# Expert weights split in the first pass and parked in DRAM, and a shorter wait for the FFN's transposition

**Profiler page.** How to read it: one execution, slowest core, us unless ns; L and a number is a source line. 1 busy time by engine, 2 the same in 40 slices (tenths; PEclk the granted TensorE clock), 3 DMA queues, 4 the chain that set the end, 5 groups by cost and what they waited for, 6 DMA issues and landing times.

```text
span 612.8 us, 7075 instructions; the slowest of 8 cores (603.5 to 612.8 us)
## 1 busy us (share of the span) xinstructions
PE 569.2 (93%) x2461; PEld 453.5 (74%) x2461; DVE 425.9 (70%) x803; ACT 350.0 (57%) x513; POOL 164.9 (27%) x170
## 2 busy tenths in 40 slices
PE   3699999999999999999999999999799897599997
PEld 2477788888888888888888888886455475488776
DVE  4366857677687677777866656565887999457766
ACT  4677486476567668648656545523547363244652
POOL 4777900000000000000000000021467447432863
PEclk9989999999999999999999999999799887587887
DMA  8985975995895796697595566406901151000000
GB/s 244 311 223 202 271 245 143 292 279 153 269 286 179 203 310 192 201 285 231 161 295 196 168 195 184 140 2 175 330 27 35 44 163 52 0 0 2 2 1 17
DMA packets 29955, 102.74 MB, mean 168 GB/s; under 512 B 3168, under 2 KB 3936, under 8 KB 29792
## 3 DMA queue, kind: packets, MB, share of 16 engines
q1 hardware_dynamic: 29920, 102.30, 54.6%
HBM read 93.64 MB, written 8.65 MB: 167 GB/s over the span
## 4 chain that ended last, share of the span: by engine, by line
PE 75%; DVE 12%; POOL 6%; ACT 3%; issue 1%; DMA 1%; SPq 0%; DVEq 0%; POOLq 0%; ACTq 0%
PE bank L1189 22%; PE bank L1191 22%; PE bank L1190 22%; PE bank L1365 2%; PE bank L1233 2%; DVE XU L1067 2%; PE bank L1266 2%; ACT hT L527 1%; DMA raw<-adj_tiles_dram 1%; ACT ahi L537 1%; POOL gparts L429 1%; POOL xlo L404 1%; PE bank L1224 1%; DVE rs_y L764 1%; POOL gparts L425 1%
## 5 line engine op out<-in xcount | busy, mean ns | idle before, releaser
L792 DVE TENSOR_TENSOR alo<-raw,ahi 128x1024 fp32r<-128x1024 f32 x128 | 162.0, 1268 | 125.5 <-ACT ahi L537 125.3
L1189 PE MATMUL bank<-ahi,xhi 128*128 128x512 f32 x512 | 204.2, 399 | 17.0 <-DVE alo L792 15.7
L537 ACT ACTIVATE ahi<-raw 128x1024 fp32r<-128x1024 f32 x128 | 134.8, 1058 | 129.1 <-PE bank L1191 102.9
L1190 PE MATMUL bank<-alo,xhi 128*128 128x512 f32 x512 | 201.2, 393 | 0.0
L1191 PE MATMUL bank<-ahi,xlo 128*128 128x512 f32 x512 | 201.0, 393 | 0.0
L1189 PEld LDWEIGHTS bank<-ahi,xhi 128*128 128x128 f32 x512 | 97.3, 190 | 40.0 <-DVE alo L792 17.0
L1190 PEld LDWEIGHTS bank<-alo,xhi 128*128 128x128 f32 x512 | 97.4, 190 | 20.7 <-issue 0.7
L1191 PEld LDWEIGHTS bank<-ahi,xlo 128*128 128x128 f32 x512 | 97.1, 190 | 20.8
L434 POOL TENSOR_SCALAR rs_v<-mv 128x4 f32<-128x4 f32 x7 | 2.5, 357 | 319.6 <-DVE mv L830 319.6
L1365 PE MATMUL bank<-wt,VM 128*128 128x256 f32 x128 | 36.8, 456 | 11.8 <-ACT VM L670 11.8
L1365 PEld LDWEIGHTS bank<-wt,VM 128*128 128x128 f32 x128 | 29.4, 233 | 18.3 <-issue 13.1
(11 more groups left out here) (234 smaller groups left out, 880.2 us busy)
## 6 DMA issues: line engine op xcount, KB each, us to landing
raw<-adj_tiles_dram SPq DMA_DIRECT2D x128, 512.0 KB, 4.5
sens<-adj_tiles_dram SPq DMA_DIRECT2D x16, 512.0 KB, 9.1
sens_dram<-sens SPq DMA_DIRECT2D x16, 512.0 KB, 6.5
wt<-sens_dram SPq DMA_DIRECT2D x8, 1024.0 KB, 13.7
stage<-moe_w_dram SPq DMA_DIRECT2D x16, 256.0 KB, 3.0
XU<-x_dram SPq DMA_DIRECT2D x3, 512.0 KB, 10.7
VM<-x_dram SPq DMA_DIRECT2D x3, 512.0 KB, 12.2
wp<-wpack_dram SPq DMA_DIRECT2D x1, 1024.0 KB, 8.9
```

The lines of the kernel that those rows point to most:

```text
L537: act.activation(ahi[n % R1][:, :], raw[n % A1][:, :], ACT.Copy).then_inc(hi_ready, 1)
L792: dve.tensor_tensor(alo[n % R1][:, :], raw[n % A1][:, :], ahi[n % R1][:, :].bitcast(f32), ALU.subtract).then_inc(lo_ready, 1)
L1189: pe.matmul(dst, whi, mhi, start=start, stop=False)
L1190: pe.matmul(dst, whi, mlo, start=False, stop=False)
```

**Timings so far.**

- median of 3 runs: 611.37 us (610.75 to 617.75)
- profiled execution, its own time: 614.28 us
- profiled span, slowest core (core 6): 612.8 us (cores: 603.5 to 612.8)
- busy: TensorE / VectorE / ScalarE / GpSimd: 93% / 70% / 57% / 27%
- chain that ended last, by engine: PE 75%, DVE 12%, POOL 6%, ACT 3%
- DMA: bytes moved, mean rate: 102.74 MB, 168 GB/s
- one raw adjacency unit, issue to landing: 512 KB, 4.5 us (median of 128)
- one expert weight, issue to landing: 256 KB, 3.0 us (median of 16)

**Task.**

```python
x = x + gnn0(layernorm(x), x2, adj, ...)     # adj @ x and adj @ x2, three small layers each, merged
x = x + ffn(layernorm(x))                    # FFN; only the KEEP best-scored of 4096 tokens get it
x = x + gnn1(layernorm(x), adj, W, B)        # sensitivity(adj) @ (z @ W + B)
x = x + moe(layernorm(x), ...):
    gate_scores = einsum('bsd,ed->bse', x, Wg) + bg
    topk_scores, topk_idx = top_k(gate_scores, 2); combine = softmax over those two
    for e in range(8):
        h = relu(x @ W1[e].T + b1[e])        # 128 -> 512
        y = h @ W2[e].T + b2[e]              # 512 -> 128
        out = out + combine[..., e:e+1] * y
```

**Patch.** The 16 expert weights are loaded, split by GpSimd and stored to DRAM as high and low parts during chunks 1 to 7 of the first pass, two or three a chunk, through two staging buffers. After the first pass eight DMAs for W1 and eight for W2 fetch the finished parts. Apart from that, the wait of the FFN's transpositions and of the merge for the layer norm's output (`z1_ready`) becomes a wait for VectorE's read of the merge's bank (`merge_read`).

```diff
+    PARTS = {1: (0, 1, 2), 2: (3, 4), 3: (5, 6), 4: (7, 8), 5: (9, 10), 6: (11, 12, 13), 7: (14, 15)}
+    EG = 2
+    PARTS_IN_AT, PARTS_OUT_AT = {7: 0, 8: 1, 11: 2}, {10: 0, 12: 1, 14: 2}
...
+            def load_raw_weights(i):
+                if i >= 2:
+                    sp.wait_ge(wlo_ready, i - 1)
+                src = moe_w1_in[:, i, :] if i < E else moe_w2_in[:, i - E, :]
+                sp.dma_start(stage[i % 2][:, :], src).then_inc(stage_in[i % 2], 16)
+
+            def store_parts(i):
+                sp.wait_ge(wlo_ready, i + 1)
+                m = slice((i % E) * HB * P, (i % E + 1) * HB * P)
+                sp.dma_start(parts_dram[0, i // E, :, m], phi[i % 2][:, :].bitcast(f32)).then_inc(parts_stored[i % 2], 16)
+                sp.dma_start(parts_dram[1, i // E, :, m], plo[i % 2][:, :].bitcast(f32)).then_inc(parts_stored[i % 2], 16)
...
+                    if c and p in PARTS_IN_AT and PARTS_IN_AT[p] < len(PARTS[c]):
+                        load_raw_weights(PARTS[c][PARTS_IN_AT[p]])
+                    if c and p in PARTS_OUT_AT and PARTS_OUT_AT[p] < len(PARTS[c]):
+                        store_parts(PARTS[c][PARTS_OUT_AT[p]])
...
-            for i in range(2 * E):
-                if i >= NST:
-                    sp.wait_ge(wlo_ready, i - NST + 1)
-                src = moe_w1_in[:, i, :] if i < E else moe_w2_in[:, i - E, :]
-                sp.dma_start(stage[i % NST][:, :], src).then_inc(stage_in[i % NST], 16)
-                if i == NST - 1:
-                    for u in range(WTL):
-                        load_weights(u)
-                if i == E + NST - 1:
-                    sp.wait_ge(down_done, HB * NC)
-                    for u in range(WTL, NC):
-                        load_weights(u)
+            for u in range(WTL):
+                load_weights(u)
+            for slot in range(2):
+                sp.wait_ge(parts_stored[slot], 16 * 2 * E)
+            for q in range(E // EG):
+                load_parts(w1hi, w1lo, 0, q, w1_in)
+            sp.wait_ge(down_done, HB * NC)
+            for u in range(WTL, NC):
+                load_weights(u)
+            for q in range(E // EG):
+                load_parts(w2hi, w2lo, 1, q, w2_in)
...
             def split_weights(i):
-                hi, lo = (w1hi[:, i, :], w1lo[:, i, :]) if i < E else ...
-                src = stage[i % NST][:, :]
-                pool.wait_ge(stage_in[i % NST], 16 * (i // NST + 1))
+                hi, lo, src = phi[i % 2][:, :], plo[i % 2][:, :], stage[i % 2][:, :]
+                pool.wait_ge(stage_in[i % 2], 16 * (i // 2 + 1))
+                if i >= 2:
+                    pool.wait_ge(parts_stored[i % 2], 32 * (i // 2))
                 pool.tensor_tensor(hi, src, zero, ALU.add).then_inc(whi_ready, 1)
                 pool.wait_ge(whi_ready, i + 1)
                 pool.tensor_tensor(lo, src, hi.bitcast(f32), ALU.subtract).then_inc(wlo_ready, 1)
+
+            for c in range(1, NC):
+                for i in PARTS[c]:
+                    split_weights(i)
+                scale(c)
...
                 if f >= 2:
                     with_ffn(f - 2)
-                split_weights(f)
...
-            for i in range(NC, 2 * E):
-                if i == E:
-                    pool.wait_ge(down_done, HB * NC)
-                if i == E + 3:
-                    place_ones()
-                split_weights(i)
+            place_ones()
...
             def residual(c):
                 own.wait()
                 dve.wait_ge(merge_done, c)
-                own.link(dve.tensor_tensor(x3[:, :, :], bank[4]..., XU[:, tiles(c - 1), :], ALU.add))
+                dve.tensor_tensor(x3[:, :, :], bank[4]..., XU[:, tiles(c - 1), :], ALU.add).then_inc(merge_read, 1)
+                dve.wait_ge(merge_read, c)
...
             def merge(c, branches):
                 if c > 1:
-                    pe.wait_ge(z1_ready, CT * (c - 1))
+                    pe.wait_ge(merge_read, c - 1)
...
             def ffn_turn(f):
                 pe.wait_ge(yT_ready, f + 1)
-                pe.wait_ge(z1_ready, CT * NC)
+                pe.wait_ge(merge_read, NC)
```

More of the change, by code:

```diff
@@ L21, in link, with build_program @@
         self.wait()
-def build_program(nc, adj_tiles, x_in, x2_in, wpack_in, rows_in, moe_w1_in, moe_w2_in, sens_dram, out, cols, first_cols, rows):
+def build_program(nc, adj_tiles, x_in, x2_in, wpack_in, rows_in, moe_w1_in, moe_w2_in, sens_dram, parts_dram, out, cols, first_cols, rows):
     f32, f32r, bf16 = mybir.dt.float32, mybir.dt.float32r, mybir.dt.bfloat16
@@ L54, in build_program @@
     NS = len(SENS)
-    NST = 4
+    PARTS = {1: (0, 1, 2), 2: (3, 4), 3: (5, 6), 4: (7, 8), 5: (9, 10), 6: (11, 12, 13), 7: (14, 15)}
+    EG = 2
+    PARTS_IN_AT, PARTS_OUT_AT = {7: 0, 8: 1, 11: 2}, {10: 0, 12: 1, 14: 2}
     COUNT_FROM, COUNT_STEP = 16, 4
@@ L161, in build_program @@
         xlo = [sb1(f"xlo{b}", [P, T, D], f32r) for b in range(2)]
+        stage = [sb1(f"stage{s}", [P, HB * P]) for s in range(2)]
+        phi = [sb1(f"phi{s}", [P, HB * P], f32r) for s in range(2)]
+        plo = [sb1(f"plo{s}", [P, HB * P], f32r) for s in range(2)]
         sens = [sb1(f"sens{s}", [P, U1 * CW]) for s in range(SB)]
@@ L195, in build_program @@
         cTs = sb("cTs", [2 * E, CW], f32r)
-        stage = [sb(f"stage{s}", [P, HB * P]) for s in range(NST)]
         w2hi = sb("w2hi", [P, E, HB, D], f32r)
@@ L244, in build_program @@
         wt_in = [sem(f"wt_in{u}") for u in range(NC)]
-        stage_in = [sem(f"stage_in{s}") for s in range(NST)]
+        stage_in, parts_stored = [sem(f"stage_in{s}") for s in range(2)], [sem(f"parts_stored{s}") for s in range(2)]
+        w1_in, w2_in = [sem(f"w1_in{q}") for q in range(E // EG)], [sem(f"w2_in{q}") for q in range(E // EG)]
         stored = sem("stored")
@@ L255, in build_program @@
         ax1_done, ax_evac, lay_done, m_ready = sem("ax1_done"), sem("ax_evac"), sem("lay_done"), sem("m_ready")
-        merge_done, z1_ready, zT_done, zT_ready = sem("merge_done"), sem("z1_ready"), sem("zT_done"), sem("zT_ready")
+        merge_done, merge_read, z1_ready, zT_done, zT_ready = sem("merge_done"), sem("merge_read"), sem("z1_ready"), sem("zT_done"), sem("zT_ready")
         u_ready, w_ready = sem("u_ready"), sem("w_ready")
@@ L346, in load_weights, with load_parts @@
                              sens_dram[U1 * u:U1 * u + U1, :, :].rearrange("a p f -> p a f")).then_inc(wt_in[u], 16)
-            for i in range(2 * E):
-                if i >= NST:
-                    sp.wait_ge(wlo_ready, i - NST + 1)
-                src = moe_w1_in[:, i, :] if i < E else moe_w2_in[:, i - E, :]
-                sp.dma_start(stage[i % NST][:, :], src).then_inc(stage_in[i % NST], 16)
-                if i == NST - 1:
-                    for u in range(WTL):
-                        load_weights(u)
-                if i == E + NST - 1:
-                    sp.wait_ge(down_done, HB * NC)
-                    for u in range(WTL, NC):
-                        load_weights(u)
+            def load_parts(whi, wlo, w, q, arrived):
+                m = slice(q * EG * HB * P, (q + 1) * EG * HB * P)
+                for half, dst in ((0, whi), (1, wlo)):
+                    sp.dma_start(dst[:, q * EG:(q + 1) * EG].rearrange("p e f -> p (e f)").bitcast(f32) if w == 0 else
+                                 dst[:, q * EG:(q + 1) * EG].rearrange("p e k d -> p (e k d)").bitcast(f32), parts_dram[half, w, :, m]).then_inc(arrived[q], 16)
+            for u in range(WTL):
[9 more added lines that the diff above has]
+                load_parts(w2hi, w2lo, 1, q, w2_in)
             sp.wait_ge(out_ready, 1)
@@ L450, in with_ffn @@
                 pool.tensor_tensor(xa(f)[:, :, :], XU[:, f * CT:(f + 1) * CT, :], VM[:, f * CT:(f + 1) * CT, :], ALU.add).then_inc(xa_ready, 1)
-            for c in range(1, NC):
-                scale(c)
             def split_weights(i):
-                hi, lo = (w1hi[:, i, :], w1lo[:, i, :]) if i < E else (w2hi[:, i - E, :, :].rearrange("p k d -> p (k d)"),
-                                                                       w2lo[:, i - E, :, :].rearrange("p k d -> p (k d)"))
-                src = stage[i % NST][:, :]
-                pool.wait_ge(stage_in[i % NST], 16 * (i // NST + 1))
+                hi, lo, src = phi[i % 2][:, :], plo[i % 2][:, :], stage[i % 2][:, :]
+                pool.wait_ge(stage_in[i % 2], 16 * (i // 2 + 1))
+                if i >= 2:
+                    pool.wait_ge(parts_stored[i % 2], 32 * (i // 2))
                 pool.tensor_tensor(hi, src, zero, ALU.add).then_inc(whi_ready, 1)
@@ L821, in residual @@
                 dve.wait_ge(merge_done, c)
-                own.link(dve.tensor_tensor(x3[:, :, :], bank[4][:, :].rearrange("p (t d) -> p t d", t=CT), XU[:, tiles(c - 1), :], ALU.add))
+                dve.tensor_tensor(x3[:, :, :], bank[4][:, :].rearrange("p (t d) -> p t d", t=CT), XU[:, tiles(c - 1), :], ALU.add).then_inc(merge_read, 1)
```

(8 more changed lines are left out.)

**Predicted.** TensorE was taken to bound the first pass, VectorE's small steps and TensorE's FFN the stretch from 427 to 528 us. Gains of about 23 us, less 3 for TensorE and 2 for the first pass, gave 593 us, range 584 to 603.

**Outcome.** Change in run time: -4.2%.

The kernel after takes 588.13 us, the kernel before, timed with it, 614.56 us (medians of four executions each; the median of 611.37 us, known before the change, is that of the first three of them); the ratio is 0.9576, with a 95% interval of 0.9517 to 0.9635. Executions in which one die ran at a visibly lower granted TensorE clock (619.32 us after the change, and 608.78 to 641.14 us in the experiments) are left out of all ratios.

What follows compares the result with a forecast made beforehand.

Steps and rivals of the forecast that it cites:

- the blocked steps ahead of the FFN: Ahead of the FFN: four VectorE steps held up by splits lose about 3.5 us; counted within a joint 6 us.
- the transposition's shorter wait: Before the FFN: removes a 3.61 us wait, with some 2.4 us of matmuls at lowered clock; within the joint 6 us.
- the splits beside the rank computation: After the first pass: moving the splits beside the rank computation and the first norm gives 3 us.
- The last four tiles: In the selection: four tiles take 4.00 us beside splits, fourteen take 3.75 without; 2.9 us gained.
- tiles 16 to 27: In the selection: about 2.5 us gained on these tiles once the splits are gone.
- the two late norms: Late norms: about 7 us gained, as their steps swell, 1.13 against 0.16 us.
- TensorE as the new limit in the neighbour sums: Neighbour sums: TensorE becomes the limit there; 3 us taken off the gain.
- Clock: From 515 to 527 us TensorE mostly idles; it follows the faster VectorE and regains about 2 us of clock.
- First pass, minus 2 us: First pass: 37 us of blocking and 12 MB more in the DMA queues cost 2 us.
- the strongest way to the other side: First pass: stores waiting for splits delay raw loads; TensorE stalls some 3 us in each of seven chunks; 615 us.
- VectorE's idle quarter: First pass: VectorE is busy 73 of 100 us, so 37 us of blocking fit into its idle time.

**Why the prediction was right, and where its steps were off.**

The main cause, as forecast: VectorE's small steps stand still while GpSimd runs a split. Before the change a VectorE step on 4 columns that started 0.05 us behind a split's instruction took 1.24 us and ended with it; with GpSimd idle such a step takes 0.16 us. Putting 16 pairs of such instructions back into the kernel after, at their old places in GpSimd's order, on a spare tile, with nothing reading them and no transfer added, took it from 588.1 to 610.7 us, 0.998 of the kernel before. Only the last eight pairs, placed behind all of GpSimd's own FFN work, cost 12.1 us in the selection (24.0 to 36.1 us) and brought 601.6 us. So it is neither the weights' transfers nor GpSimd's order, but the standstill itself.

The Trainium skill, "SBUF — State Buffer", section "SBUF: two separate sides", has the rule: VectorE and GpSimd share a port pair under an exclusive lock; a VectorE instruction with two SBUF inputs and a GpSimd instruction that reads SBUF compete for it, and while one holds it for a whole instruction, "the other fully blocks". The traces agree: 1.24 us beside an instruction of 1.27 us, both ending within 0.02 us.

Step by step, the numbers being those of the slowest cores where nothing else is said. The stages are: up to the start of the last chunk's residual (VectorE's add behind the last merge), from there to the first selected tile, the selection up to the end of its last tile, and from there to the last copy.

- **Up to the first selected tile.** Forecast: 6 us for the blocked steps ahead of the FFN together with the transposition's shorter wait, and 3 for the splits beside the rank computation. Measured: 62.2 to 51.9 us, 10.3 less. The size holds; the share given to the wait is the step that failed. The forecast took the 3.61 us of TensorE's idle time as something that the shorter wait removes. With the old wait put back the kernel took 583.5 and 585.3 us, no more than with the new one: without splits the layer norm ends 3.6 us sooner after the residual and is there when TensorE comes. With the shorter wait alone the old kernel gained 0.36% (0.17 to 0.56%), for TensorE then waited 5.66 us at the first count of the selection, for the same VectorE. An idle gap on TensorE that VectorE ends goes only when VectorE is faster; letting TensorE start earlier moved the gap to the next place where the two meet.
- **The selection.** Forecast: 2.9, 2.5 and 7 us, in all 12.4. Measured: 38.5 to 24.0 us, 14.5 less. The last four tiles went from 4.00 to 1.15 us as forecast; tiles 16 to 27 gave 2.9 us (forecast 2.5) and the two late norms 8.8 (forecast 7), so the term that was too small is that of the norms, which were estimated and not counted step by step.
- **TensorE as the new limit in the neighbour sums, minus 3 us.** It didn't show. TensorE had done all the neighbour sums that it could and stood idle for 1.01 us when it began the rest, 0.8 us after the last selected tile (511.4 to 512.2 us); 48 matmuls were left then, as many as before the change. From there on it was busy 12.82 of 13 us.
- **Clock, plus 2 us.** About right. From the last selected tile to the end it is 82.5 us before and 72.3 after on the slowest cores, 10.2 less, but most of that belongs to this one execution of the kernel before, in which cores 4 to 7 ran at a mean clock of 0.94. On its cores 0 to 3 the same stage takes 73.9 to 76.7 us, so that 1 to 4 us come back. Before, TensorE was busy 8.6 of 20 us around the end of the selection at a mean granted clock of 0.65; after, it was busy nearly all the time at 1.00. With the splits left in place and only the wait shortened the stage took 74.1 to 76.7 us, and with the eight late pairs put back 73.9 to 76.8.
- **First pass, minus 2 us.** Too small. In the five runs with all sixteen weights split there, the last residual starts 2.3 to 5.1 us later on the mean of the cores (4.2 in the kernel after, and 9.8 on its slowest core). The reason that the forecast had named as the strongest way to the other side, that stores which wait for a split hold up the raw loads behind them, isn't it: with the stores issued later SyncE waited 0.8 us for splits, not 34.5, and the time was 588.4 us. What shows in the traces is the standstill once more. "VectorE's idle quarter" is a mean over the stage, but TensorE waits for one of VectorE's steps at once: the low part of the small layers' outputs, 0.68 to 0.69 us before the change and up to 1.79 beside a split. TensorE waited for it 0 to 0.7 us on a core before and 0.2 to 5.8 us after; behind the longest of these waits (2.51 us) its granted clock was 0.51 for 6.7 us. With only two of the sixteen weights split there it waited 0.5 to 3.5 us on seven cores, nearly all of it beside those two weights' splits. That run took 584.1 us, which is not clear of the noise: two executions with all sixteen took 583.5 and 585.3. How much the longer landing of the raw units (median 4.5 to 6.2 us) adds, by making the steps ahead late, was not parted.

The measured 588.1 us lies 5 us under the forecast 593: the 3 us deducted for TensorE didn't come about, and the stages up to the end of the selection gave 3.4 us more. Against that stands what the first pass cost beyond its 2 us, 0.3 to 3.1, and the clock's share is known to some 2 us only. That the number came out this close is in part luck, since the errors are of both signs.

**What to carry to other kernels.**

Count an instruction of GpSimd that reads SBUF as time of VectorE as well wherever VectorE runs a chain of small steps: a 1.05 to 1.3 us instruction turns a 0.16 us step into one of its own length. Move such work to a stage where VectorE is only needed by throughput and TensorE is the limit: here 16 pairs of such instructions cost 22.6 us when they were repeated behind the first pass, and the same number delayed the end of the first pass by 2.3 to 5.1 us when they were moved into it. Even there, look for single steps of VectorE that TensorE waits for at once, and keep the work away from them (this wasn't tried here). And before shortening a wait, look whether the engine that ends it also ends the next one.

**What the runs showed of the hardware that had not been expected.**

Not every VectorE instruction beside one of GpSimd's stands still. In the kernel before, a reduction and the statistics ran beside a split at their usual lengths (0.66 us, and 0.28 us for each of the four), and the comparison ahead, which started 0.01 us before the split, took its usual 0.66 us too. The same comparison took 1.45 us in an earlier round, where a split had started 0.11 us before it:

```profile
446.83 1.04 POOL L460 TENSOR_TENSOR w1hi<-stage,cp 128x512 fp32r<-128x512 f32 x1
...
446.94 1.45 DVE L1018 TENSOR_TENSOR ms<-khi,thr 128x480 f32<-128x480 f32 x1
...
473.48 0.66 DVE L1018 TENSOR_TENSOR ms<-klo,thr 128x480 f32<-128x480 f32 x1
473.49 1.77 POOL L462 TENSOR_TENSOR w1lo<-stage,w1hi 128x512 fp32r<-128x512 f32 x1
...
474.17 0.66 DVE L981 TENSOR_REDUCE cnt<-ms 128x15 bf16<-128x480 f32 x1
474.74 0.86 DVE L862 BATCH_NORM_STATS2 bnx<-x 128x6 f32<-128x128 f32 x4
```

Where the comparison came first, it was the split that got longer, 1.77 instead of 1.27 us. In the kernel after, two steps with two inputs ran at 0.16 us beside GpSimd's memset, which reads nothing, and the next such step beside its select, which reads, took 0.62:

```profile
506.48 0.53 POOL L509 MEMSET x<- 16x512 f32 x1
506.58 0.16 DVE L784 SCALAR_TENSOR_TENSOR rs_t<-rs_y 128x4 f32<-128x4 f32 x1
506.78 0.16 DVE L785 TENSOR_TENSOR rs_t<-rs_t,rs_v 128x4 f32<-128x4 f32 x1
...
507.15 0.62 POOL L510 TENSOR_SCALAR_AFFINE_SELECT x<-x 16x512 f32<-16x512 f32 x1
507.18 0.62 DVE L784 SCALAR_TENSOR_TENSOR rs_t<-rs_y 128x4 f32<-128x4 f32 x1
```

The same section of the Trainium skill's "SBUF — State Buffer" says that an instruction of VectorE with two SBUF inputs competes only with a GpSimd instruction that reads SBUF, and that whoever starts first has the pair; the trace agrees with both, 0.16 against 0.62 us, and 1.77 us for the split that came second.
